# Token stage of a small vision tower: elementwise work on VectorE alone, no turn by DMA, and the partition halves as 64-row matmul tiles

## The chip, the cores and the metric

One core of a Trainium2 chip. The time is that of one execution on the device, in microseconds (us). The engines of a core are TensorE (PE in the profile; PEld is its weight loads), VectorE (DVE), ScalarE (ACT), GpSimd (POOL) and SyncE (SP). Each has its own instruction stream, and they wait for each other by semaphores.

## The reference, cut to what matters

The program computes a tower of two layers (attention and a mixture of experts in each) on 8 images of 257 tokens of width 256. The change lies in what makes the 256 tokens of each image, a state-space kernel:

```python
dt = jnp.exp(log_dt)                          # (256,)
A = -jnp.exp(inv_A_real) + 1j * A_imag        # (256, 64)
dtA = A * dt[:, None]
dA = (1.0 + dtA / 2) / (1.0 - dtA / 2)
C_term = C * B[None]                          # C: (8, 256, 64), the input x; B: (256, 64)
V = jnp.exp(jnp.log(dA)[:, :, None] * jnp.arange(256))
K = 2.0 * jnp.einsum('chn,hnl->chl', C_term, V).real      # (8, 256, 256)
```

For each of the 256 positions `h` it is a complex product over `n` = 64 terms, between `C * B` for 8 images and the powers `dA ** l`, l = 0 to 255. All of it is f32.

## The kernel before

The program (class `Tower`) is written engine by engine, in stages. Between two stages stands a barrier: every engine drains, adds one to `stage_done` and waits for all five (L354, L349). Within a stage each engine has a function `sp`, `act`, `pool`, `dve` or `pe`, run in the order in which it is written; no scheduler moves anything. A wait of an engine on its own earlier result (`own.wait()`) is explicit.

Stage 1, `load_constants`: SyncE issues the loads of `s4_small` (B, A and dt), of the constants `cst`, of C (`s4_c`) in four transfers of 64 partitions each (L387), of the class token into `X`, and a write of zeroes over `rows_in` in DRAM. It then waits until `s4_small`, `cst` and the class token are in.

Stage 2, `s4_tokens`, is the token stage. A power is split as `dA ** l = dA ** (32 a) * dA ** j`, with a = 0 to 7 and j = 0 to 31. The table `u` holds `dA ** j` (real and imaginary part), the table `gs` holds `2 B dA ** (32 a)` (real part, imaginary part with the sign turned, and the first negated). The token values are then matmuls over partitions: weights `u` (32 columns j), moving data the products `C * gs` (8 images x 8 values of a = 64 columns).

- Layout: partition p is term p % 64, of one of two halves of the positions: partitions 0 to 63 hold positions 0 to 127 and partitions 64 to 127 hold 128 to 255. The free axis holds the 128 positions of a half.
- VectorE computes `dA` (L520 to L557). The tables are then built by VectorE for the first 88 of the 128 columns (`S4_DVE = 88`) and by GpSimd for the other 40: levels of 1, 2, 4 and 8 powers (L452 to L455), three squarings (L465 to L470), three levels of `gs` (L477 to L480), and the level of 15 powers.
- Turn by DMA: real and imaginary part of one position have to lie on different partitions, so that one matmul of 128 rows sums both. SyncE and ScalarE issue four DMAs that copy `gs` into `gp` (L422) and four that copy `u` into `v` (L426), each moving 64 partitions.
- Products (`products`, L495): 8 blocks of 32 positions; in each, 8 TENSOR_TENSOR of 128 x 512 elements, for 4 groups `t` of 8 positions and 2 values `m`. VectorE makes five of them and GpSimd three (`ON_POOL`). A block waits until TensorE is done with the block two before it (`k_ready`).
- TensorE (L599): per block 64 matmuls of 128 rows, 32 weight columns and 64 moving columns, to four column tiles (PSUM partitions 32 t) in turn. For f32 a matmul stands in the trace as two weight loads and two matmul records, called two passes below.
- VectorE turns the results from PSUM into `X` by 32 x 32 transposes (L569), 8 of them after the sixth block of products and 8 at the end.

The next stage, the layer norm, begins on VectorE with L695, on GpSimd with memsets (L764) and on SyncE with the loads of the attention weights.

Of the kernel before, what the change touches and what calls it, by code (L numbers as in the profile page):

```python
# [18 lines left out]
ACT = mybir.ActivationFunctionType  # L19
# [23 lines left out]
S4_DVE = 88  # L43
# [105 lines left out]
class Tower:  # L149
# [75 lines left out]
    def memory_s4(self, s):  # L225
        sb = self.sb
        self.s4_small = sb(s, "s4_small", [P, 5, P])
        self.s4_tmp = sb(s, "s4_tmp", [P, 8, P])
        self.s4_sq = sb(s, "s4_sq", [P, 3, 2, P])
        self.s4_c = sb(s, "s4_c", [P, 2, NB, 2 * P])  # L230
        self.s4_u = sb(s, "s4_u", [P, 2, P, 32])
        self.s4_v = sb(s, "s4_v", [P, 2 * P, 32])
        self.s4_gs = sb(s, "s4_gs", [P, 3, P, 8])
# [144 lines left out]
    def load_constants(self):  # L378
        A, X = self.A, self.X
        cls_loaded, cleared = self.sem("cls_loaded"), self.sem("cleared")  # L380

        def sp(e):
            e.dma_start(self.s4_small[:], A["s4_small"]).then_inc(self.loaded, 16)
            e.dma_start(self.cst[:], A["consts"]).then_inc(self.loaded, 16)
            for r in range(2):
                for g in range(2):
                    e.dma_start(self.s4_c[64 * r:64 * r + 64, :, :, P * g:P * g + P], A["s4_c"][64 * g:64 * g + 64]).then_inc(self.s4_loaded, 16)  # L387
            e.wait_ge(cleared, 2)
            e.dma_start(X[0:NB, NT - 1, :], A["cls"].to_broadcast([NB, D])).then_inc(cls_loaded, 16)
# [4 lines left out]
            e.wait_ge(self.loaded, 32)  # L394
            e.wait_ge(cls_loaded, 16)
# [7 lines left out]
    def s4_tokens(self):  # L403
# [4 lines left out]
        small, tmp, u, v, sq = self.s4_small, self.s4_tmp, self.s4_u, self.s4_v, self.s4_sq  # L408
        gs, gp, c, X = self.s4_gs, self.s4_gp, self.s4_c, self.X
        prod = self.s4_p[:].rearrange("p s m t q c a -> p (s m t q c a)").rearrange("p (m r h j) -> p m r h j", m=2, r=2, h=P)  # L410
        own_dve, own_pool = self.sem("s4_own_dve"), self.sem("s4_own_pool")
        ones, w_ready, g_ready, g_negated, u_ready = (self.sem(f"s4_{n}") for n in ("ones", "w_ready", "g_ready", "g_negated", "u_ready"))
        g_moved = self.sem("s4_g_moved")
        v_moved = [self.sem(f"s4_v_moved{g}") for g in range(2)]
        p_dve, p_pool, k_ready = self.sem("s4_p_dve"), self.sem("s4_p_pool"), self.sem("s4_k_ready")
        QB = 32 // S4_Q
        BLOCKS = 2 * QB
        ON_POOL = ((3, 0), (3, 1), (2, 1))

        def move_g(e, r):  # L420
            for g in range(2):
                e.dma_start(gp[64 * r:64 * r + 64, :, P * g:P * g + P], gs[64 * g:64 * g + 64, r:r + 2]).then_inc(g_moved, 16)  # L422

        def move_u(e, r):
            for g in range(2):
                e.dma_start(v[64 * r:64 * r + 64, P * g:P * g + P], u[64 * g:64 * g + 64, r]).then_inc(v_moved[g], 16)  # L426

        def sp(e):
            e.wait_ge(g_ready, 2)
            move_g(e, 0)  # L430
            e.wait_ge(u_ready, 2)
            move_u(e, 0)
            e.wait_ge(self.rows_cleared, 16)

        def act(e):
            e.wait_ge(g_ready, 2)
            e.activation(gs[:, 2], gs[:, 0], ACT.Copy, scale=-1.0).then_inc(g_negated, 1)
            e.wait_ge(g_negated, 1)
            move_g(e, 1)
            e.wait_ge(u_ready, 2)  # L440
            move_u(e, 1)

        def tables(e, own, a, z):

            def wide(x, shape):
                return x.to_broadcast([P, 2, z - a, shape])

            def level(n, count):
                t = prod[:, :, :, a:z, 0:count]
                own.wait()  # L450
                for m in range(2):
                    own.did(e.tensor_tensor(t[:, m], u[:, :, a:z, 1:count + 1], wide(u[:, m:m + 1, a:z, n:n + 1], count), ALU.mult))  # L452
                own.wait()
                own.did(e.tensor_tensor(u[:, 0, a:z, n + 1:n + 1 + count], t[:, 0, 0], t[:, 1, 1], ALU.subtract))
                return e.tensor_tensor(u[:, 1, a:z, n + 1:n + 1 + count], t[:, 0, 1], t[:, 1, 0], ALU.add)  # L455

            own.did(e.tensor_scalar(gs[:, 0, a:z, 0], small[:, 0, a:z], 2.0, None, ALU.mult))
            own.did(e.tensor_scalar(gs[:, 1, a:z, 0], small[:, 1, a:z], -2.0, None, ALU.mult))
            for n in (1, 2, 4, 8):
                own.did(level(n, n))  # L460

            re, im = u[:, 0, a:z, 16], u[:, 1, a:z, 16]
            for k in range(3):
                own.wait()
                own.did(e.tensor_tensor(prod[:, 0, 0, a:z, 0], re, re, ALU.mult))  # L465
                own.did(e.tensor_tensor(prod[:, 0, 1, a:z, 0], im, im, ALU.mult))
# [16 lines left out]
            level(16, 15).then_inc(u_ready, 1)

        def products(e, blk, mine, done):

            g, k = divmod(blk, QB)
            if blk >= 2:
                e.wait_ge(k_ready, blk - 1)
            for t, m in mine:  # L490
                h = P * g + 32 * t + S4_Q * k
                shape = [P, S4_Q, NB, 8]
                left = c[:, m, :, h:h + S4_Q].rearrange("p c q -> p q c").unsqueeze(3).to_broadcast(shape)
                right = gp[:, m, h:h + S4_Q].unsqueeze(2).to_broadcast(shape)
                last = e.tensor_tensor(self.s4_p[:, blk % 2, m, t], left, right, ALU.mult)  # L495
            last.then_inc(done, 1)

        def products_ready(e):
            e.wait_ge(self.s4_loaded, 64)
            e.wait_ge(u_ready, 2)  # L500
            e.wait_ge(g_moved, 64)

        def dve(e):
# [54 lines left out]
            own.wait()  # L558
            e.nop().then_inc(w_ready, 1)

            tables(e, own, 0, S4_DVE)
            products_ready(e)
# [1323 lines left out]
```

## Time and profile before

| what | us |
|---|---|
| median of 3 runs | 1707.09 |
| lowest and highest run | 1701.25, 1726.81 |
| the profiled execution, its own time | 1703.59 |
| its span, first to last instruction | 1701.8 |
| TensorE busy in the span | 1333.1 |
| VectorE busy in the span | 885.8 |
| token stage and loads ahead of it: first instruction of the next stage | 136.81 |

Times in the rows are counted from the start of the span. The span is 1.8 us shorter than the execution's time. Busy times say how much an engine did, not what the end waited for; that is read from the chain that ended last, which is followed back from the last instruction, at each step to what released it. Matmuls overlap, so many of them divided by the time from the first to the last give the time of one, not the mean duration.

### The profile page before, as it was taken

How to read it: one execution, taken by the hardware profiler on the slowest of the kernel's cores; microseconds unless marked ns; L12 is line 12 of the kernel's file. 1: busy time of each engine (PE TensorE's matmuls, PEld its weight loads, DVE VectorE, ACT ScalarE, POOL GpSimd, SP SyncE). 2: the span in 40 equal slices, each digit the busy share in tenths (PEclk: the TensorE clock that was granted, in tenths of full speed). 3: DMA queues.
4: the chain of work that ended last, by engine and by line, in shares of the span. 5: the costliest groups of instructions: out<-in, count | busy, mean ns of one | idle time of the engine just before them, and what ended most of it. 6: DMA issues, size and time to landing. Idle time of an engine off the chain costs nothing.

```text
span 1701.8 us, 30847 instructions
## 1 busy us (share of the span) xinstructions
PE 1333.1 (78%) x11341; PEld 1101.4 (65%) x11341; DVE 885.8 (52%) x1761; ACT 480.6 (28%) x897; POOL 682.2 (40%) x624
## 2 busy tenths in 40 slices
PE   0043988888745999999999999598999854989970
PEld 0042976666624989898989888496444633878970
DVE  6688555555166433333333345753776256545552
ACT  0001433333032322222222222232555121334420
POOL 4866320222234455555564034700133214464534
PEclk9985989999977999999999999596999976999995
DMA  6422000110023333333332012100011112354523
GB/s 189 99 52 65 2 1 3 29 30 29 27 75 99 115 100 100 106 102 103 103 109 70 13 44 60 38 2 1 17 43 31 28 35 83 101 157 135 156 63 112
DMA packets 68200, 115.90 MB, mean 68 GB/s; under 512 B 15264, under 2 KB 49180, under 8 KB 67676
## 3 DMA queue, kind: packets, MB, share of 16 engines
q0 software_dynamic: 21248, 62.74, 12.2%
q1 hardware_dynamic: 46364, 48.04, 9.5%
q10 hardware_dynamic: 448, 3.15, 0.8%
q8 instruction: 100, 1.64, 0.4%
q14 instruction: 40, 0.33, 0.1%
HBM read 80.52 MB, written 26.81 MB: 63 GB/s over the span
## 4 chain that ended last, share of the span: by engine, by line
PE 66%; DVE 12%; POOL 6%; SPq 4%; DMA 4%; issue 3%; ACT 3%; DVEq 0%; POOLq 0%; ACTq 0%
PE psAll L1544 22%; PE psAll L1572 13%; PE psAll L899 4%; PE psAll L1558 4%; SPq L874 4%; PE psAll L933 3%; PE psAll L952 3%; PE psAll L981 3%; PE psAll L1006 2%; DVE rows_a L714 2%; POOL rows_in L1640 2%; DVE s_p L495 2%; PE psAll L913 1%; ACT a_e L1095 1%; DVE a_nm L1212 1%
## 5 line engine op out<-in xcount | busy, mean ns | idle before, releaser
L1544 PE MATMUL psAll<-w_hi,e_x 128*128 x800 | 268.6, 401 | 9.4 <-issue 9.4
L1572 PE MATMUL psAll<-w_hi,e_hl 128*128 (+1 forms) x1368 | 270.7, 287 | 2.7 <-issue 1.6
L1572 PEld LDWEIGHTS psAll<-w_hi,e_hl 128*128 128x128 f32 x1368 | 222.4, 193 | 5.4 <-issue 3.3
L1212 DVE TENSOR_REDUCE a_nm<-psAll 128x2 f32<-128x482 f32 (+1 forms) x256 | 155.0, 669 | 75.5 <-PE psAll L933 75.5
L1572 PE MATMUL psAll<-w_lo,e_hl 128*128 (+1 forms) x684 | 194.2, 284 | 0.0
L1095 ACT ACTIVATE a_e<-psAll 128x512 f32<-128x512 f32 x256 | 135.5, 603 | 182.8 <-PE psAll L952 182.8
L1544 PEld LDWEIGHTS psAll<-w_hi,e_x 128*128 128x128 f32 x800 | 151.0, 189 | 39.2 <-issue 10.1
L1720 DVE TENSOR_TENSOR e_h<-e_act,psAll 128x512 f32<-128x512 f32 x114 | 78.3, 687 | 180.5 <-PE psAll L1544 172.9
L1544 PE MATMUL psAll<-w_lo,e_x 128*128 x400 | 156.9, 392 | 0.0
L1670 POOL TENSOR_TENSOR w_lo<-w_stage,w_hi 128x1024 fp32r<-128x1024 f32 x64 | 153.1, 2393 | 5.4
L1608 ACT ACTIVATE e_hl<-psAll 128x512 fp32r<-128x512 f32 x171 | 96.2, 596 | 173.3 <-PE psAll L1558 171.4
L1544 PE MATMUL psAll<-w_hi,x_hl 128*128 128x512 f32 x340 | 118.4, 415 | 19.9 <-DVEq L354 19.9
L1572 PEld LDWEIGHTS psAll<-w_lo,e_hl 128*128 128x128 f32 x684 | 131.8, 193 | 2.2
L1705 DVE TENSOR_TENSOR e_hl<-psAll,e_hl 128x512 fp32r<-128x512 f32 x171 | 112.4, 685 | 26.1 <-ACT e_hl L1608 25.9
L1688 POOL DMA_INDIRECT n_rows<-rows_out,where x68 | 65.4, 962 | 147.2 <-DMA rows_out<-e_y 95.3
L1668 POOL CAST w_hi<-w_stage 128x1024 fp32r<-128x1024 f32 x64 | 67.1, 1049 | 112.8 <-DVE e_y L1736 92.9
L1620 ACT ACTIVATE e_act<-psAll 128x512 f32<-128x512 f32 x114 | 68.1, 598 | 155.9 <-PE psAll L1544 155.9
L599 PE MATMUL psAll<-s_p,s_v 128*32 128x64 f32 x1024 | 24.4, 281 | 109.5 <-DMA s_v<-s_u 90.2
L1640 POOL DMA_INDIRECT rows_in<-n_rows,where x68 | 69.2, 1018 | 83.6 <-DVEq L354 63.4
L599 PEld LDWEIGHTS psAll<-s_p,s_v 128*32 128x32 f32 x1024 | 23.3, 153 | 110.4 <-issue 98.2
L1544 PEld LDWEIGHTS psAll<-w_hi,x_hl 128*128 128x128 f32 x340 | 67.4, 198 | 34.5 <-DVEq L354 20.6
L981 PE MATMUL psAll<-a_e,a_v_all 128*32 128x256 f32 x1024 | 69.4, 389 | 24.8 <-ACT a_e L1095 21.3
(254 smaller groups left out, 2510.5 us busy)
## 6 DMA issues: line engine op xcount, KB each, us to landing
w_stage<-in_ffn POOLq DMA_DIRECT2D x64, 512.0 KB, 4.1
e_rows<-rows_in SPq DMA_DIRECT2D x80, 128.0 KB, 3.1
rows_out<-e_y SPq DMA_DIRECT2D x80, 128.0 KB, 1.9
a_q<-a_mt SPq DMA_DIRECT2D x512, 0.5 KB
a_R<-inv_dram POOLq DMA_DIRECT2D x64, 128.0 KB, 2.8
w_stage<-in_ffn SPq DMA_DIRECT2D x16, 512.0 KB, 4.1
rows_in<-s_zero SPq DMA_DIRECT2D x1, 5120.0 KB, 18.4
s_c<-in_s_c SPq DMA_DIRECT2D x4, 512.0 KB, 8.7
```

The source lines that it names most:

```text
L874: e.dma_start(a_q[row:P:32, te, at:at + 32], self.a_mt[p:p + 4, n % 4]).then_inc(injected[n % 4], 16)
L981: m = e.matmul(SB[0][ROWS[r], 0:256], v_all[:, b, kt, 17 * h:17 * h + 32], self.a_e[:, n % 2, r, 256 * kt:256 * kt + 256], start=kt == 0, ...
L1095: e.activation(self.a_e[:, n % 2, r], SB[r], ACT.Exp).then_inc(S["exp"], 1)
L1212: e.tensor_reduce(self.a_nm[:, s, r:8:4], SA[r].rearrange("p (i k) -> p i k", k=256)[:, :, 0:NK], AX, ALU.max, negate=True).then_inc(S["ma ...
L1544: m = e.matmul(psS[:, bank, :], x(z, dt), w_of(a, PW * j + (PW // DT) * dt + 512 * c, 512), start=k == 0, stop=k == 2 * DT + 1)
L1572: m = e.matmul(psY[:, 0, 0:D], self.e_hl[:, z, at], w_of(a, O2 + D * (4 * c + f), D), start=c == 0 and f == 0 and k == 0, stop=c == HALVES ...
L1608: e.activation(self.e_hl[:, 0, 4 * b:4 * b + 4].rearrange("p f t -> p (f t)"), psT[:, b], ACT.Copy).then_inc(S["hhi"], 1)
L1620: e.activation(self.e_act[:, c], psS[:, c, :], ACT.Silu).then_inc(S["act"], 1)
L1640: e.indirect_dma_start(self.rows_in, bass.IndirectOffsetOnAxis(ap=self.where[0:m, j, n:n + 1], axis=0), self.n_rows[0:m, n, :], None).then ...
L1670: split.did(e.tensor_tensor(self.w_hl[L][1][:, slot, at], stage, self.w_hl[L][0][:, slot, at].bitcast(F32), ALU.subtract))
L1705: e.tensor_tensor(lo, psT[:, b], hi.bitcast(F32), ALU.subtract).then_inc(S["hlo"], 1)
L1720: e.tensor_tensor(self.e_h[:, c], self.e_act[:, c], psS[:, 2 + c, :], ALU.mult).then_inc(S["hraw"], 1)
```

## The change

- Loads: `s4_c` is loaded once, by one transfer of 128 partitions, ahead of `cst`. SyncE ends stage 1 when `s4_small` is in; `cst` and the class token are awaited by SyncE in the token stage, before its end.
- The tables are built by VectorE alone, for all 128 columns. A squaring has four instructions instead of five. GpSimd only sets the first column of `u`.
- No turn by DMA: `gp` and `v` are gone. Instead the real part of the complex product is summed over four streams of products instead of two: `STREAMS` names for each the part of C, the table of `gs` and the part of `u`. Each half of the partitions is a matmul of its own, of 64 rows.
- A block of products is now 8 positions of two groups `t` (with both halves of the partitions: 32 positions), four streams of two instructions, all eight on VectorE. There are again 8 blocks.
- TensorE: per block 128 matmuls of 64 rows, to four tiles in turn (two groups of columns, two halves of rows), accumulated over four streams.
- ScalarE loads its table ahead with one small instruction and then negates one table of `gs`.
- All 16 transposes into `X` come after the last block.

The diff, cut to what is spoken of:

```diff
-        self.s4_v = sb(s, "s4_v", [P, 2 * P, 32])
-        self.s4_gp = sb(s, "s4_gp", [P, 2, 2 * P, 8])
-        self.s4_p = sb(s, "s4_p", [P, 2, 2, 4, S4_Q, NB, 8])
+        self.s4_p = sb(s, "s4_p", [P, 2, 4, 2, S4_Q, NB, 8])
...
-            e.dma_start(self.s4_small[:], A["s4_small"]).then_inc(self.loaded, 16)
+            e.dma_start(self.s4_small[:], A["s4_small"]).then_inc(small_loaded, 16)
+            e.dma_start(self.s4_c[:], A["s4_c"]).then_inc(self.s4_loaded, 16)
             e.dma_start(self.cst[:], A["consts"]).then_inc(self.loaded, 16)
-            for r in range(2):
-                for g in range(2):
-                    e.dma_start(self.s4_c[64 * r:64 * r + 64, :, :, P * g:P * g + P], A["s4_c"][64 * g:64 * g + 64]).then_inc(self.s4_loaded, 16)
             e.wait_ge(cleared, 2)
-            e.dma_start(X[0:NB, NT - 1, :], A["cls"].to_broadcast([NB, D])).then_inc(cls_loaded, 16)
+            e.dma_start(X[0:NB, NT - 1, :], A["cls"].to_broadcast([NB, D])).then_inc(self.loaded, 16)
...
-            e.wait_ge(self.loaded, 32)
-            e.wait_ge(cls_loaded, 16)
+            e.wait_ge(small_loaded, 16)
...
         def sp(e):
-            e.wait_ge(g_ready, 2)
-            move_g(e, 0)
-            e.wait_ge(u_ready, 2)
-            move_u(e, 0)
+            e.wait_ge(self.loaded, 32)
             e.wait_ge(self.rows_cleared, 16)
...
-                own.did(e.tensor_tensor(prod[:, 1, 0, a:z, 0], re, im, ALU.mult))
+                own.did(e.scalar_tensor_tensor(sq[:, k, 1], re, 2.0, im, ALU.mult, ALU.mult))
                 own.wait()
-                own.did(e.tensor_tensor(sq[:, k, 0, a:z], prod[:, 0, 0, a:z, 0], prod[:, 0, 1, a:z, 0], ALU.subtract))
-                own.did(e.tensor_scalar(sq[:, k, 1, a:z], prod[:, 1, 0, a:z, 0], 2.0, None, ALU.mult))
+                own.did(e.tensor_tensor(sq[:, k, 0], prod[:, 0, 0, :, 0], prod[:, 0, 1, :, 0], ALU.subtract))
...
+        STREAMS = ((0, 0, 0), (1, 1, 0), (0, 1, 1), (1, 2, 1))
+        BLOCKS = 2 * (32 // S4_Q)
...
+        def where(blk):
+
+            k, th = divmod(blk, 2)
+            return S4_Q * k, (2 * th, 2 * th + 1)
+
+        def products(e, blk):
+            q, ts = where(blk)
             if blk >= 2:
                 e.wait_ge(k_ready, blk - 1)
-            for t, m in mine:
-                h = P * g + 32 * t + S4_Q * k
-                shape = [P, S4_Q, NB, 8]
...
+            for n, (m, kind, _) in enumerate(STREAMS):
+                for j, t in enumerate(ts):
+                    h = slice(32 * t + q, 32 * t + q + S4_Q)
+                    shape = [P, S4_Q, NB, 8]
+                    left = c[:, m, :, h].rearrange("p c q -> p q c").unsqueeze(3).to_broadcast(shape)
+                    last = e.tensor_tensor(self.s4_p[:, blk % 2, n, j], left, gs[:, kind, h].unsqueeze(2).to_broadcast(shape), ALU.mult)
+            last.then_inc(p_ready, 1)
...
+            tables(e, own)
+            e.wait_ge(negated, 1)
+            e.wait_ge(self.s4_loaded, 16)
+            for blk in range(BLOCKS):
+                products(e, blk)
+            e.wait_ge(k_ready, BLOCKS)
+            for b in range(NB):
+                for g in range(2):
                     src = self.psAll[:, 4 * g:4 * g + 4].rearrange("p n (q c a) -> p c a (n q)", q=8, c=NB)[:, b]
                     e.transpose(X[:, 2 * b + g].rearrange("p (a j) -> p a j", a=8), src)
...
         def pe(e):
             e.wait_ge(ones, 2)
             for blk in range(BLOCKS):
...
+                e.wait_ge(p_ready, blk + 1)
+                first, ts = where(blk)
                 for q in range(S4_Q):
-                    for m in range(2):
-                        for t in range(4):
-                            at = S4_Q * k + q
-                            last = e.matmul(self.psAll[32 * t:32 * t + 32, 4 * g + at // 8, 64 * (at % 8):64 * (at % 8) + 64],
-                                            v[:, P * g + 32 * t + at, :], self.s4_p[:, blk % 2, m, t, q].rearrange("p c a -> p (c a)"),
-                                            start=(m == 0), stop=(m == 1))
+                    for n, (_, _, r) in enumerate(STREAMS):
+                        for j, t in enumerate(ts):
+                            for g in range(2):
+                                at, rows = first + q, slice(64 * g, 64 * g + 64)
+                                last = e.matmul(self.psAll[32 * t:32 * t + 32, 4 * g + at // 8, 64 * (at % 8):64 * (at % 8) + 64],
+                                                u[rows, r, 32 * t + at, :], self.s4_p[rows, blk % 2, n, j, q].rearrange("p c a -> p (c a)"),
+                                                start=(n == 0), stop=(n == 3))
                 last.then_inc(k_ready, 1)
```

How the instructions stand now. On TensorE, at the start of the token stage before (a row is an instruction or a run of equal ones, with the semaphores it waits for):

```order
L599 MATMUL psAll<-s_p,s_v 32x64 [waits s4_p_dve,s4_v_moved0,s4_p_pool,s4_ones,stage_done]
L599 MATMUL psAll<-s_p,s_v 32x64 x63
L599 MATMUL psAll<-s_p,s_v 32x64 [waits s4_p_pool,s4_p_dve]
L599 MATMUL psAll<-s_p,s_v 32x64 x63
L599 MATMUL psAll<-s_p,s_v 32x64 [waits s4_p_pool,s4_p_dve]
```

and at the same place in the changed kernel, where L562 is the matmul:

```order
L562 MATMUL psAll<-s_p,s_u 32x64 [waits s4_p_ready,s4_ones,stage_done]
L562 MATMUL psAll<-s_p,s_u 32x64 x127
L562 MATMUL psAll<-s_p,s_u 32x64 [waits s4_p_ready]
L562 MATMUL psAll<-s_p,s_u 32x64 x127
L562 MATMUL psAll<-s_p,s_u 32x64 [waits s4_p_ready]
```

Between two waits of TensorE stand 128 matmuls where 64 stood; there are eight such blocks in both.

On VectorE, from the end of the tables to the layer norm, before (L477 to L480 are the last level of `gs`, L452 to L455 the level of 15 powers, L495 the products, L569 the transposes):

```order
L477 TENSOR_TENSOR s_p<-s_gs,s_sq 128x2x88x4 x2
L479 TENSOR_TENSOR s_gs<-s_p 128x88x4
L480 TENSOR_TENSOR s_gs<-s_p 128x88x4
L452 TENSOR_TENSOR s_p<-s_u 128x2x88x15 x2
L454 TENSOR_TENSOR s_u<-s_p 128x88x15
L455 TENSOR_TENSOR s_u<-s_p 128x88x15
L495 TENSOR_TENSOR s_p<-s_c,s_gp 128x512 x30
L569 STREAM_TRANSPOSE X<-psAll 128x256 x8
L495 TENSOR_TENSOR s_p<-s_c,s_gp 128x512 x10
L569 STREAM_TRANSPOSE X<-psAll 128x256 x8
L695 BN_STATS n_stat<-X 128x6 x17
```

and in the changed kernel, where the same work has the lines L459 to L462, L435 to L438, L482 and L550:

```order
L459 TENSOR_TENSOR s_prod<-s_g,s_sq 128x256x4 x2
L461 TENSOR_TENSOR s_g<-s_prod 128x128x4
L462 TENSOR_TENSOR s_g<-s_prod 128x128x4
L435 TENSOR_TENSOR s_prod<-s_u 128x256x15 x2
L437 TENSOR_TENSOR s_u<-s_prod 128x128x15
L438 TENSOR_TENSOR s_u<-s_prod 128x128x15
L482 TENSOR_TENSOR s_p<-s_c,s_g 128x512 x64
L550 STREAM_TRANSPOSE X<-psAll 128x256 x16
L658 BN_STATS n_stat<-X 128x6 x17
```

The table instructions are wider (128 columns for 88), the products are 64 for 40, and the first eight transposes have moved behind them.

On SyncE, the first stage and what it waits for at its end, before:

```order
L383 DMA s_small<-in_s_small 128x640
L384 DMA cst<-in_consts 128x670
L387 DMA s_c<-in_s_c 64x16x128 x4
L389 DMA X<-in_cls 8x256 [waits cleared]
L392 DMA rows_in<-s_zero 128x40x256
L349 ISA [waits cls_loaded,loaded,stage_done]
```

and in the changed kernel:

```order
L382 DMA s_small<-in_s_small 128x640
L383 DMA s_c<-in_s_c 128x2048
L384 DMA cst<-in_consts 128x670
L386 DMA X<-in_cls 8x256 [waits cleared]
L389 DMA rows_in<-s_zero 128x40x256
L348 ISA [waits small_loaded,stage_done]
```

One issue of `s_c` stands where four stood, and the stage's last wait is on `small_loaded` alone.

## Rows read from the trace of the kernel before

**Rows 1.** Chain that ended last, first 200 us: start us, us, what

```profile
7.63 7.13 DMA X<-in_cls
14.87 0.71 DVE s_tmp L520
...
73.08 16.96 DMA s_v<-s_u
...
127.65 6.26 PE psAll L599 x256
...
136.81 5.65 DVE n_stat L695 x17
```

**Rows 2.** Timeline of SyncE's queue, first 10 us: start us, us, instruction

```profile
0.75 0.42 SPq L383 DMA_DIRECT2D s_small<-in_s_small  x1
...
1.68 5.91 SPq L387 DMA_DIRECT2D s_c<-in_s_c  x4
7.63 2.09 SPq L389 DMA_DIRECT2D X<-in_cls  x1
```

**Rows 3.** DMA issues of the first 200 us: KB each, median us to landing

```profile
s_small<-in_s_small SPq DMA_DIRECT2D x1, 320.0 KB, 2.9
```

**Rows 4.** Timeline of VectorE, pieces: start us, us, instruction, count, idle before

```profile
17.50 3.18 DVE L531 SCALAR_TENSOR_TENSOR s_tmp<-s_tmp 128x256 f32<-128x256 f32 x7
...
25.41 0.25 DVE L457 TENSOR_SCALAR s_gs<-s_small 128x88 f32<-128x88 f32 x1
...
25.86 0.95 DVE L452 TENSOR_TENSOR s_p<-s_u 128x176 f32<-128x176 f32 x2
...
77.64 11.87 DVE L495 TENSOR_TENSOR s_p<-s_c,s_gp 128x512 f32<-128x512 f32 x10 [13.22 <-DMA s_gp<-s_gs]
...
117.59 2.75 DVE L569 STREAM_TRANSPOSE X<-psAll 128x256 f32<-128x256 f32 x8
...
128.12 2.48 DVE L495 TENSOR_TENSOR s_p<-s_c,s_gp 128x512 f32<-128x512 f32 x4
```

**Rows 5.** Tables' stretch: us; busy (count) of PE, PEld, DVE, ACT, POOL; clock; DMA

```profile
25.41:64.45 39.04, 0.00 (x0) 0.00 (x0) 38.15 (x49) 0.00 (x0) 37.35 (x44) 1.00 0.05 19
```

**Rows 6.** Timeline of TensorE's loads (PEld) and matmuls (PE) in the token stage

```profile
90.21 5.56 PEld L599 LDWEIGHTS psAll<-s_p,s_v 128*32 128x32 f32 x222 [90.21 <-issue]
...
97.56 0.75 PE L599 MATMUL psAll<-s_p,s_v 128*32 128x64 f32 x35 [1.64 <-issue]
...
100.96 3.64 PE L599 MATMUL psAll<-s_p,s_v 128*32 128x64 f32 x128 [2.65 <-DVE s_p L495]
...
106.88 1.99 PE L599 MATMUL psAll<-s_p,s_v 128*32 128x64 f32 x128 [2.27 <-DVE s_p L495]
...
114.73 5.25 PEld L599 LDWEIGHTS psAll<-s_p,s_v 128*32 128x32 f32 x220 [6.02 <-issue]
...
120.15 0.59 PEld L599 LDWEIGHTS psAll<-s_p,s_v 128*32 128x32 f32 x36 [0.17 <-issue]
```

**Rows 7.** Stretches with the granted clock (the third from last), columns as in rows 5

```profile
100.90:104.80 3.90, 3.64 (x128) 3.40 (x128) 3.90 (x5) 0.00 (x0) 2.69 (x3) 0.50 0.02 4
106.80:109.00 2.20, 1.99 (x128) 1.83 (x128) 2.20 (x3) 0.00 (x0) 2.20 (x2) 1.00 0.03 7
...
114.70:119.10 4.40, 4.34 (x164) 4.37 (x168) 4.40 (x10) 0.00 (x0) 0.60 (x1) 0.50 0.02 4
```

**Rows 8.** The page: instructions of each engine; packets and MB of TensorE's instruction queue

```profile
PE 1333.1 (78%) x11341; PEld 1101.4 (65%) x11341; DVE 885.8 (52%) x1761; ACT 480.6 (28%) x897; POOL 682.2 (40%) x624
...
q8 instruction: 100, 1.64, 0.4%
```

**Rows 9.** DMA rates of 90.2 to 134.1 us in 40 equal slices (slice 0 first)

```profile
GB/s 239 194 194 179 15 0 0 0 15 0 0 0 15 0 0 0 0 15 0 0 0 0 0 0 15 0 0 0 0 0 15 0 0 0 0 0 15 0 0 15
```

**Rows 10.** TensorE's groups by form, whole span: busy us, mean ns of one, idle before

```profile
L981 PE MATMUL psAll<-a_e,a_v_all 128*32 128x256 f32 x1024 | 69.4, 389 | 24.8 <-ACT a_e L1095 21.3 <-DVE a_y L1225 0.6
...
L1006 PE MATMUL psAll<-a_wo,a_y 128*128 128x256 f32 x256 | 59.6, 393 | 9.0 <-DVE X L1249 9.0
```

More of the change, by code:

```diff
@@ L42 @@
 S4_Q = 8
-S4_DVE = 88
 EPS = 1e-5
@@ L403, in s4_tokens @@
     def s4_tokens(self):
[L408 to L426, printed above, removed]
+        small, tmp, u, sq = self.s4_small, self.s4_tmp, self.s4_u, self.s4_sq
@@ L433, in sp @@
             e.wait_ge(self.rows_cleared, 16)
         def act(e):
[L436 to L446, printed above, removed]
+            e.wait_ge(ones, 2)
+            e.activation(self.s4_warm[:], u[:, 0, 0, 0:1], ACT.Copy)
@@ L448, in level, with pool, tables, wide @@
+            e.wait_ge(g_ready, 1)
+            e.activation(gs[:, 2], gs[:, 0], ACT.Copy, scale=-1.0).then_inc(negated, 1)
+        def pool(e):
+            e.memset(u[:, 0, :, 0:1], 1.0).then_inc(ones, 1)
+            e.memset(u[:, 1, :, 0:1], 0.0).then_inc(ones, 1)
+        def tables(e, own):
+            def wide(x, n):
+                return x.to_broadcast([P, 2, P, n])
             def level(n, count):
-                t = prod[:, :, :, a:z, 0:count]
+                t = prod[:, :, :, :, 0:count]
@@ L457, in tables @@
-            own.did(e.tensor_scalar(gs[:, 0, a:z, 0], small[:, 0, a:z], 2.0, None, ALU.mult))
-            own.did(e.tensor_scalar(gs[:, 1, a:z, 0], small[:, 1, a:z], -2.0, None, ALU.mult))
+                own.did(e.tensor_tensor(u[:, 0, :, n + 1:n + 1 + count], t[:, 0, 0], t[:, 1, 1], ALU.subtract))
+                own.did(e.tensor_tensor(u[:, 1, :, n + 1:n + 1 + count], t[:, 0, 1], t[:, 1, 0], ALU.add))
+            own.did(e.tensor_scalar(gs[:, 0, :, 0], small[:, 0], 2.0, None, ALU.mult))
@@ L480, in tables @@
-                own.did(e.tensor_tensor(gs[:, 1, a:z, n:2 * n], t[:, 0, 1], t[:, 1, 0], ALU.subtract))
+                own.did(e.tensor_tensor(gs[:, 0, :, n:2 * n], t[:, 0, 0], t[:, 1, 1], ALU.add))
+                own.did(e.tensor_tensor(gs[:, 1, :, n:2 * n], t[:, 0, 1], t[:, 1, 0], ALU.subtract))
             own.wait()
             e.nop().then_inc(g_ready, 1)
-            level(16, 15).then_inc(u_ready, 1)
-        def products(e, blk, mine, done):
-            g, k = divmod(blk, QB)
+            level(16, 15)
@@ L488, in products @@
+            own.wait()
+        def where(blk):
[3 more added lines that the diff above has]
+            q, ts = where(blk)
             if blk >= 2:
                 e.wait_ge(k_ready, blk - 1)
-            for t, m in mine:
-                h = P * g + 32 * t + S4_Q * k
-                shape = [P, S4_Q, NB, 8]
-                left = c[:, m, :, h:h + S4_Q].rearrange("p c q -> p q c").unsqueeze(3).to_broadcast(shape)
-                right = gp[:, m, h:h + S4_Q].unsqueeze(2).to_broadcast(shape)
-                last = e.tensor_tensor(self.s4_p[:, blk % 2, m, t], left, right, ALU.mult)
@@ L557, in dve @@
             own.did(e.scalar_tensor_tensor(u[:, 1, :, 1], zi, 2.0, omz, ALU.mult, ALU.mult))
[L558 to L562, printed above, removed]
-            mine = [(t, m) for t in range(4) for m in range(2) if (t, m) not in ON_POOL]
-            def into_x(g):
-                e.wait_ge(k_ready, QB * (g + 1))
-                for b in range(NB):
+            tables(e, own)
[6 more added lines that the diff above has]
+                for g in range(2):
                     src = self.psAll[:, 4 * g:4 * g + 4].rearrange("p n (q c a) -> p c a (n q)", q=8, c=NB)[:, b]
                     e.transpose(X[:, 2 * b + g].rearrange("p (a j) -> p a j", a=8), src)
-            for blk in range(BLOCKS):
-                products(e, blk, mine, p_dve)
-                if blk == QB + 1:
-                    into_x(0)
-            into_x(1)
-        def pool(e):
-            own = Own(e, own_pool)
-            e.memset(u[:, 0, :, 0:1], 1.0).then_inc(ones, 1)
-            e.memset(u[:, 1, :, 0:1], 0.0).then_inc(ones, 1)
-            e.wait_ge(ones, 2)
-            e.wait_ge(w_ready, 1)
-            tables(e, own, S4_DVE, P)
-            products_ready(e)
-            for blk in range(BLOCKS):
-                products(e, blk, ON_POOL, p_pool)
         def pe(e):
```

41 lines of the change are left out of this document (17 added, 24 removed).

## The prediction

> **What bounds the kernel now.** I read the chain that ended last first. In its first 137 us, the token stage, the work goes from one engine or queue to the next: SyncE waits for the landing of `X<-in_cls` until 14.76, VectorE and GpSimd share the tables, the turn by DMA takes 16.96 us (from 73.08), then come VectorE's products and TensorE's last 6.3 us (from 127.65), and the next stage starts at 136.81 [rows 1]. SyncE's issues show why the first wait is long: four `s_c` issues take 5.91 us, and the one of `X` behind them 2.09 [rows 2], while `s_small`, all that the arithmetic needs, had landed 2.9 us after its issue [rows 3]. The timeline of VectorE gives its prices [rows 4]: a dependent chain of seven 256-element steps takes 3.18 us (0.454 a step: 0.267 at an element per 1.04 ns, and 0.19 on top). Four 512-element products with GpSimd idle take 2.48 us, a pitch of 0.60 (0.533 and 0.065 on top); ten, most of them beside GpSimd's products, take 11.87. So the sharing costs a product up to 1 us. The tables stretch is 39.04 us with both engines busy for 37 to 38 [rows 5].
>
> Last I read TensorE's bursts, since the change doubles their instructions. A matmul is here two passes, each a weight load and a matmul (1024 of each for 512). A pass takes 3.64/128 = 28.4 ns at the granted clock of 0.50 (1.2 GHz) and 1.99/128 = 15.5 ns at 1.00 (2.4 GHz) [rows 6, 7]. In both bursts of two blocks that run on without a wait, the loads stop once, for no wait of their own: after 222 of 256, until 97.56, and after 220 of 256, until 120.15 ("issue") [rows 6]. Between the two stops lie 512 passes less a few missing records. Instructions come in packets, 100 in the run of 1.64 MB for 11,341 loads and 11,341 matmuls [rows 8], so one holds about 128 passes with what stands between; 512 passes are four packets. The strip of DMA rates over 90.2 to 134.1 (slices of 1.1 us, each "15" a packet) has packets in the slices just ahead of both stops (slice 4, to 95.7, and slice 24, to 117.6) and eight in all for eight blocks of 128 passes [rows 9]. I read: TensorE holds the packet it is in and the next, asks for one more when it crosses into the next, and stops if that is not there when it crosses again.
>
> **The change part by part.** All times are on the profiled span.
>
> *Start.* One load is awaited, landing at 0.75 + 2.9 = 3.65 [rows 2, 3]; with the stage's barrier VectorE starts at 3.8 instead of 14.87. `s_c` as one transfer of whole rows, `cst`, `X` and the zeroes go on beside 50 us of VectorE work and cost nothing; if SyncE were held in an issue again it would be 2 to 3 us more.
>
> *Front.* From 14.87 to 25.41 are 10.5 us [rows 1, 4], unchanged but for one stop: 10.4, so 14.2.
>
> *Tables, all 128 columns on VectorE.* Elements: levels 6 x 128 x 30 = 23,040, squares 12 x 128 = 1,536, the `gs` levels 6 x 128 x 7 = 5,376, scalings 256: 30,208, at 1.04 ns 31.5 us. On top, per level two independent and two dependent starts, 0.51: eight levels 4.1, three squarings 1.5. Short runs: the first two L452 took 0.95 for 176 elements each [rows 4] where this model gives 0.6, so I add 1.5. Together 38.6, and products start at 53.1 with the handover. From the other side, the measured 39.04 for 88 columns scaled by 128/88 is 56.8, 18 us more. I take the low end, since GpSimd, with which the 39.04 were shared, now stands idle, and with it idle the products ran at the model's 0.60 [rows 4].
>
> *Turn by DMA.* Its 16.96 us and the DMA of `gp` go. ScalarE's negation hides beside the last level (12.5 us).
>
> *Products.* 64 instead of 40 on VectorE, at 0.60: 8 x 0.60 = 4.8 us a block, 38.4 in all. First block ready at 57.9.
>
> *TensorE.* 1024 matmuls of 64 rows in place of 512 of 128: 2048 passes. Side by side work of tiles shows for four column tiles: 69.4/1024 = 68 ns a pass of 256 columns [rows 10], against 59.6/256 = 233 untiled. Column and row tiles at once, as here, stand in no row; I take 15.5 and 28.4 as before. By speed alone a block is 256 x 15.5 = 4.0 us, less than 4.8. But it is two packets of instructions. The first 222 passes are there at the start; cold for about 4.4 us, as a burst was at 114.7 to 119.1 [rows 7], they end at 63.3, when the packet asked for at 60 is just in. 1826 passes remain, 14 more packets and 34 passes. What a packet costs when each is late: from the crossing (128 passes before the stop, about 117.3) to 120.15 are 2.85 us, more by whatever the sequencer runs ahead; two packets in the strip are never closer than three slices, 3.3 us, mostly four, 4.4 [rows 9]. I take 3.4, near the shortest distance seen. 63.4 + 14 x 3.4 + 0.5 = 111.5. At 1.2 GHz 128 passes take 3.6, so the clock adds little on top.
>
> The Trainium skill has a rule against this (TensorE: Matmul & The Clock Gate, "Back-to-back issue gap": start to start never below about 25 ns). By it the passes alone would take 51.2 us and the time would be 1681; the 15.5 ns of the trace say no such floor holds here.
>
> *Turn into X.* 16 transposes after the last block instead of 8: 2.9 (from 133.9, TensorE's end, to 136.81) and 8 more at 2.75/8 [rows 1, 4] is 5.6. Stage end 117.1 instead of 136.81: 19.7 less. What follows is untouched and only moves. 1703.59 - 19.7 = 1683.9. The profiled execution lies 3.5 below the median of the runs and 2.3 above the fastest; I forecast 1685.
>
> **The rivals.**
> A, the forecast: packets of instructions set the token stage, 1685 (1676 to 1698 for 2.85 to 4.4 us a packet).
> B, VectorE sets it: the two stops were something else, or packets come sooner when asked for steadily. Then 53.1 + 38.4 + 1.5 (first block cold) + 4.0 (last block) + 5.6 = 102.6, a gain of 34.2: 1669. For it: one stop is only 0.17 us, and the other followed heavy DMA traffic. Against: both stand at the same place of a multiple of four packets. The Trainium skill would have it so (Runtime: NRT & Kernel Launch, "Instruction fetch mechanics": 2048 instructions held by TensorE, the refill mostly hidden); the stops after some 444 say that it held two blocks of 256.
> C, slower than before: after a stop the next packet is asked for late. After 97.56 the next comes in slice 8 (99.0 to 100.1), after 120.15 in slice 30 (123.1 to 124.2) [rows 9], so from packet to packet 4.4 to 6.6. With 5.5 the stage ends at 63.4 + 77 + 0.5 + 5.6 = 146.5: 1713, and it is slower from 4.8 us a packet on. Against: in both cases TensorE soon stood in a wait for VectorE (100.96, 127.65), which may be what held the request; after the change it seldom waits so.
> D: half-row tiles don't run side by side. At 233/4 = 58 ns a pass (estimate from the untiled row) 2048 passes take 119 us: 1749. Two side by side would give 29 ns, 3.7 us a packet, which the packets hide nearly. Against: rows 10.
>
> **How the numbers follow.** A 0.60, B 0.18, C 0.16, D 0.04, the rest 0.02. 2% is about what a measurement of this kernel can tell from no change; 2% below 1707 is 1673. Faster by over 2% takes half of B and a sliver of A: 0.11. Slower by over 2% is D: 0.05. Within: 0.84. The range 1667 to 1709 holds A with both bounds of a packet and of the tables (1702), B, and the near part of C.
>
> **What would show it.** VectorE's first step at about 3.8; products from about 53 with 0.68 us each; TensorE's L562 in pieces of 128 passes with stops named "issue", and instruction packets every 3.4 us, 108 in the run; VectorE then idle for `k_ready`; the next stage at 117. Wrong if L562 runs through in blocks that wait for VectorE (B), if packets are 5 us apart (C), or if passes are over 30 ns at 2.4 GHz (D); if the tables take over 45 us, VectorE's own speed was misjudged.

## The result and the profile after

| | before | changed |
|---|---|---|
| median, us | 1711.89 (12 runs) | 1695.23 (12 runs) |
| lowest and highest, us | 1701.25, 1726.81 | 1688.24, 1704.43 |
| profiled execution, us | 1703.59 | 1689.44 |
| its span, us | 1701.8 | 1687.6 |
| first instruction of the next stage (layer norm), us | 136.81 | 121.69 |

The ratio is 0.9897 (95%: 0.9861 to 0.9934): a gain of 1%, within 2% as forecast, and 10 us short of the forecast median. The span is 14.2 shorter; the token stage gained 15.1, and 0.9 was given back behind it. That the time lies in the forecast's range says little by itself, since rival B's 1669 lay in it too; what carries the forecast are the token stage's own rows. All times below are read from profiled executions, mostly the time at which the layer norm begins, since only the token stage was changed.

The start of the chain that ended last, in order of time (start us, us, what), which answers to [rows 1]:

```profile
0.75 2.96 DMA s_small<-in_s_small
3.75 0.71 DVE s_tmp L502
...
53.42 4.92 DVE s_p L482 x8
58.47 7.56 PE psAll L562 x346
66.03 1.34 issue
67.37 1.99 PE psAll L562 x128
69.36 1.48 issue
...
94.08 3.38 PE psAll L562 x128
97.82 2.07 PE psAll L562 x128
99.89 1.39 issue
...
115.41 0.73 PE psAll L562 x34
116.16 1.77 DVE X L550 x5
117.93 3.68 DVEq L353
121.69 5.65 DVE n_stat L658 x17
```

The landing of `X` and the turn of u are gone from the chain. From 58.47 to 116.16 it runs on TensorE and on "issue", where before the turn (16.96), two stretches of VectorE's products and two of TensorE stood.

SyncE's queue, first 10 us (as [rows 2]), with an issue in 0.4 us where the four of `s_c` took 5.91:

```profile
0.75 0.42 SPq L382 DMA_DIRECT2D s_small<-in_s_small  x1
1.24 0.41 SPq L383 DMA_DIRECT2D s_c<-in_s_c  x1
1.69 0.43 SPq L384 DMA_DIRECT2D cst<-in_consts  x1
2.16 0.38 SPq L386 DMA_DIRECT2D X<-in_cls  x1
```

VectorE's timeline (start us, us, instruction, count, idle before), as [rows 4]:

```profile
14.44 1.08 DVE L435 TENSOR_TENSOR s_prod<-s_u 128x256 f32<-128x256 f32 x2
...
53.42 9.72 DVE L482 TENSOR_TENSOR s_p<-s_c,s_g 128x512 f32<-128x512 f32 x16
64.88 4.91 DVE L482 TENSOR_TENSOR s_p<-s_c,s_g 128x512 f32<-128x512 f32 x8 [1.74 <-PE psAll L562]
...
95.34 4.90 DVE L482 TENSOR_TENSOR s_p<-s_c,s_g 128x512 f32<-128x512 f32 x8 [3.62 <-PE psAll L562]
...
116.16 5.42 DVE L550 STREAM_TRANSPOSE X<-psAll 128x256 f32<-128x256 f32 x16 [9.22 <-PE psAll L562]
```

A product takes 0.61 (9.72/16). VectorE waits for TensorE ahead of each of the last six blocks, so it isn't what bounds the stage.

TensorE's timeline in the same columns, as [rows 6]; ten more pieces of 128 lie in the gap:

```profile
58.47 7.56 PE L562 MATMUL psAll<-s_p,s_u 64*32 64x64 f32 x350 [58.47 <-DVE s_p L482]
67.37 1.99 PE L562 MATMUL psAll<-s_p,s_u 64*32 64x64 f32 x128 [1.34 <-issue]
70.84 1.88 PE L562 MATMUL psAll<-s_p,s_u 64*32 64x64 f32 x128 [1.48 <-issue]
74.85 1.99 PE L562 MATMUL psAll<-s_p,s_u 64*32 64x64 f32 x128 [2.13 <-issue]
...
115.41 0.71 PE L562 MATMUL psAll<-s_p,s_u 64*32 64x64 f32 x34 [1.47 <-issue]
```

After the first 350 passes each piece has exactly 128. At full clock it runs 1.9 to 2 us (15.5 ns a pass), then TensorE stands in "issue" for another 1.3 to 2.1. From 91.3 to 98 the granted clock was 0.50 (1.2 GHz), by the row of that stretch (columns as in [rows 5]):

```profile
91.30:98.00 6.70, 4.98 (x192) 4.50 (x186) 3.08 (x6) 0.00 (x0) 0.00 (x0) 0.50 0.02 5
```

The piece at 94.08 took 3.38 there, and the next began at 97.82, 3.74 after it, no later than after a piece at full clock (3.46 to 4.01). TensorE's own speed didn't count.

Instructions' packets on the page, as [rows 8]; 8 more than the 100 before, for 1024 more passes, 128 each:

```profile
q8 instruction: 108, 1.77, 0.4%
```

The DMA rates of 60 to 116 us in 40 slices of 1.4 us, as [rows 9]. A "12" is a packet, and apart from them nothing moves: 15 in 56 us, every second or third slice.

```profile
GB/s 12 0 0 12 0 0 12 0 12 0 0 12 0 0 12 0 12 0 0 12 0 0 12 0 0 12 0 12 0 0 12 0 12 0 0 12 0 12 0 0
```

The same rates from 66 to 76 us in 40 slices of 0.25 us show where a packet stands beside the pieces that began at 67.37, 70.84 and 74.85:

```profile
GB/s 0 0 0 0 0 0 0 0 0 66 0 0 0 0 0 0 0 0 0 0 0 0 0 0 0 66 0 0 0 0 0 0 0 0 0 0 0 0 0 0
```

The first packet is moved at 68.4, 1.0 after its piece began, and the next piece begins 2.4 later. Over the 13 packets of the steady part it is 1.0 to 1.6 and then 2.3 to 2.9. So the transfer itself is a small part of the wait.

### The profile page after: what moved, and what is told of

It reads as the page before. It is cut to its first block, busy times and chain, and to the rows that moved or that the text cites. A ratio compares the mean times of both kernels' runs of the same rounds, so it can differ in the third digit from the quotient of the medians.

```text
span 1687.6 us, 32814 instructions
## 1 busy us (share of the span) xinstructions
PE 1348.3 (80%) x12365; PEld 1115.2 (66%) x12365; DVE 878.8 (52%) x1782; ACT 481.2 (29%) x898; POOL 599.8 (36%) x551
## 4 chain that ended last, share of the span: by engine, by line
PE 69%; DVE 13%; issue 5%; POOL 4%; SPq 3%; ACT 3%; DMA 3%; DVEq 0%; ACTq 0%; POOLq 0%
PE psAll L1507 22%; PE psAll L1535 14%; PE psAll L862 4%; PE psAll L1521 4%; PE psAll L896 3%; PE psAll L915 3%; PE psAll L944 3%; SPq L837 3%; PE psAll L969 3%; PE psAll L562 2%; DVE rows_a L677 2%; POOL rows_in L1603 2%; ACT a_e L1058 2%; PE psAll L876 1%; DVE a_nm L1175 1%
## 5 line engine op out<-in xcount | busy, mean ns | idle before, releaser
L562 PE MATMUL psAll<-s_p,s_u 64*32 64x64 f32 x2048 | 35.7, 235 | 80.4 <-DVE s_p L482 58.5
L1603 POOL DMA_INDIRECT rows_in<-n_rows,where x68 | 68.4, 1006 | 83.2 <-DVEq L353 63.1
L562 PEld LDWEIGHTS psAll<-s_p,s_u 64*32 64x32 f32 x2048 | 33.2, 119 | 82.7 <-issue 82.7
```

Of the source, the lines that this page charges most:

```text
L562: last = e.matmul(self.psAll[32 * t:32 * t + 32, 4 * g + at // 8, 64 * (at % 8):64 * (at % 8) + 64], u[rows, r, 32 * t + at, :], self.s4_p ...
L1603: e.indirect_dma_start(self.rows_in, bass.IndirectOffsetOnAxis(ap=self.where[0:m, j, n:n + 1], axis=0), self.n_rows[0:m, n, :], None).then ...
```

## The experiments

In the expectations P stands for the forecast (packets of instructions set the pace), V for VectorE and T for TensorE's own work. Experiments 2, 3 and 4 compute only part of the sum, or a wrong one, and are single runs (1696.12, 1678.76 and 1721.2 us); only their token stage is used.

**1. The start alone.** The kernel before with only the start changed (`s_c` issued in the token stage):

```diff
-            e.wait_ge(self.loaded, 32)
-            e.wait_ge(cls_loaded, 16)
+            e.wait_ge(small_loaded, 16)
```

> The kernel before with the start of the change alone: SyncE waits for s_small only, the four loads of s_c are issued at the head of the token stage. It asks how much of the gain is the start. Additive theory: VectorE starts at 3.8 instead of 14.9 and all that follows moves by 11.1, the layer norm at 125.7, time 0.9935 of before; so the rest of the change (no turn by DMA, VectorE alone, half-row tiles) brought only 4 us. Rival: the loads now collide with something and the layer norm comes later than 127.

VectorE's timeline at the end of the stage:

```profile
121.69 2.77 DVE L569 STREAM_TRANSPOSE X<-psAll 128x256 f32<-128x256 f32 x8 [3.09 <-PE psAll L599]
124.58 5.65 DVE L695 BATCH_NORM_STATS2 n_stat<-X 128x6 f32<-128x256 f32 x17
```

The layer norm begins at 124.58, 12.2 earlier than before; median 1694.6, ratio 0.9942 (0.9883 to 1.0002), so in the whole time the gain isn't clear of noise. Of the 12.2, 11.1 are the earlier start; another 0.9 is the turn, 16.02 us here for 16.96. Against the 121.69 of the changed kernel, all the rest of the change (no turn, no sharing, four streams) is worth 2.9 us.

**2. Shorter matmuls, as many.** The changed kernel, where three streams of four move 16 columns instead of 64:

```diff
-    ... 64 * (at % 8):64 * (at % 8) + 64], ...
+    w = 64 if n == 0 else 16
+    ... 64 * (at % 8):64 * (at % 8) + w], ...
```

> The changed kernel, but three of the four streams move 16 columns instead of 64 (so three quarters of the sums are left out for 48 of 64 columns); the instructions of TensorE are as many as before. Theory P (instruction packets set TensorE's pace in the token stage): nothing changes, pieces of 128 passes every 3.7 us, the layer norm starts at 121.7 within 1 us. Rival T (the array, its half-row tiles and their streaming set the pace): 112 instead of 256 columns a set, so a block falls from 7.2 us to about 3.2, VectorE's 4.9 us a block take over, and the layer norm starts at about 102.

TensorE's timeline:

```profile
58.53 3.93 PE L563 MATMUL psAll<-s_p,s_u 64*32 64x64 f32 x222 [58.53 <-DVE s_p L482]
63.72 2.25 PE L563 MATMUL psAll<-s_p,s_u 64*32 64x16 f32 x128 [1.27 <-issue]
67.46 2.33 PE L563 MATMUL psAll<-s_p,s_u 64*32 64x16 f32 x128 [1.49 <-issue]
```

The layer norm begins at 121.29: nothing gained, as P has it. The test decides nothing against T, since the passes got no shorter (2.25/128 = 17.6 ns on the mean, three of four with 16 columns). What it adds is the first stop. The first 222 passes took 17.7 ns each instead of 26, and TensorE stopped after 222 instead of 350: it came to the end of the second packet before the third was there. It had crossed into the second after 94 passes, at 58.53 + 94 x 0.0177 = 60.2, and went on at 63.72, 3.5 after that. In the steady part it went on 3.74 after it had crossed (63.72 to 67.46). The crossing at 60.2 is reckoned at an even pace; the packet was moved at 61.2, and TensorE went on 2.5 after that, as in the changed kernel.

**3. Half the matmuls, all the products.**

```diff
+    if n < 2:
         last = e.matmul(...)
```

> The changed kernel with the matmuls of two of the four streams left out (half of the sum is missing), all 64 products still made. Theory P: eight packets for eight blocks, 3.7 us a block, less than VectorE's 4.9, so VectorE sets the pace: products end at about 92, the layer norm starts at 99.5 to 101.5. Rival T gives the same here, so this run decides only together with e2_short; a rival by which VectorE's products or the waits between the two engines set the pace expects no gain.

TensorE's and VectorE's timelines of this kernel:

```profile
58.41 3.64 PE L563 MATMUL psAll<-s_p,s_u 64*32 64x64 f32 x128 [58.41 <-DVE s_p L482]
63.14 1.99 PE L563 MATMUL psAll<-s_p,s_u 64*32 64x64 f32 x128 [1.09 <-DVE s_p L482]
...
53.36 38.62 DVE L482 TENSOR_TENSOR s_p<-s_c,s_g 128x512 f32<-128x512 f32 x64
...
100.58 5.65 DVE L659 BATCH_NORM_STATS2 n_stat<-X 128x6 f32<-128x256 f32 x17
```

VectorE makes its 64 products without a stop, TensorE waits for it, no "issue" is left, and the layer norm begins at 100.58, 21.1 earlier. One packet to a block of 4.8 us isn't felt; two are.

**4. Half the products, all the matmuls.** TensorE reads the products of two streams twice.

```diff
-            for n, (m, kind, _) in enumerate(STREAMS):
+            for n, (m, kind, _) in enumerate(STREAMS[:2]):
...
-    ... self.s4_p[rows, blk % 2, n, j, q] ...
+    ... self.s4_p[rows, blk % 2, n % 2, j, q] ...
```

> The changed kernel with VectorE making only the products of streams 1 and 2 (32 instead of 64), which TensorE reads twice; the matmuls are all there, so the values are wrong in half of the sum. Theory P: only the first block comes earlier, by 2.4 us, and the layer norm starts at 119.3. Rival V (VectorE and the hand-over of blocks set the pace): a block falls by 2.4 us, 16 us or more in all, to 105 or less.

The layer norm begins at 120.61, 1.1 earlier, with half of VectorE's 39 us of products taken away. V has fallen. TensorE began 2.4 earlier, as expected (56.02), but its 13 pieces of 128 took 3.82 each (64.65 to 114.32) where the changed kernel's took 3.70; so 1.1 was left where 2.4 was expected. In experiment 2 it is 3.66: the time of a packet isn't the same in every run. TensorE's pieces have the form of the changed kernel's (two of them; then the layer norm):

```profile
64.65 1.99 PE L562 MATMUL psAll<-s_p,s_u 64*32 64x64 f32 x128 [1.20 <-issue]
68.11 1.88 PE L562 MATMUL psAll<-s_p,s_u 64*32 64x64 f32 x128 [1.47 <-issue]
...
120.61 5.65 DVE L658 BATCH_NORM_STATS2 n_stat<-X 128x6 f32<-128x256 f32 x17
```

The whole of this run took 1721.2 us. Its span is 31.8 longer than the changed kernel's, and 28 of that lie between the layer norm and the group of 96 matmuls in the attention stage (120.61 to 463.11, against 121.69 to 436.16), with the same 2595 matmul records but a granted clock of 0.81 there, against 0.90. Why the clock was lower isn't known.

**5. A quarter of the matmuls for two more additions.** In one of the two groups of a block VectorE adds the products two by two: 10 instructions and 96 matmuls in a block (a packet and a half), the full result.

```diff
+            own.wait()
+            for n in (0, 2):
+                into = self.s4_p[:, blk % 2, n, 0]
+                last = e.tensor_tensor(into, into, self.s4_p[:, blk % 2, n + 1, 0], ALU.add)
```

> The changed kernel, but of one of the two position groups of a block VectorE adds the two products that meet the same weights, so a block has 10 VectorE instructions and 96 matmuls (1.5 packets) instead of 8 and 128. Theory P: VectorE 6.1 us a block, TensorE 1.5 x 3.7 = 5.6; products end near 102, the layer norm starts at 111 to 114, 8 to 10 us ahead of the changed kernel. Rival T (array time): the position group with four streams still takes as long on its tiles, TensorE stays at 7.2 us a block, and with VectorE's additions the layer norm comes at 121 or later.

VectorE's timeline at the end of the stage:

```profile
113.63 5.65 DVE L666 BATCH_NORM_STATS2 n_stat<-X 128x6 f32<-128x256 f32 x17
```

Layer norm at 113.63; median 1679.89, ratio 0.9886 (0.9815 to 0.9958). That interval holds the changed kernel's 0.9897, so the gain is shown in the stage and not in the whole time. More work on the engine that P says is not the bound, and 8.1 us less.

**6. The turn kept, everything on VectorE.** The kernel of experiment 1 with `S4_DVE = P` and `ON_POOL = ()`: tables and products on VectorE, with the turn by DMA and 512 matmuls of 128 rows.

```diff
-S4_DVE = 88
+S4_DVE = P
...
-        ON_POOL = ((3, 0), (3, 1), (2, 1))
+        ON_POOL = ()
```

> The kernel before, with the changed kernel's start and with all tables and products on VectorE, but with the turn by DMA and the 512 matmuls of 128 rows kept: half the TensorE instructions of the changed kernel, eight packets for the products instead of sixteen. If packets of instructions set the changed kernel's pace (P), this one is ahead of it although the 17 us of the turn of u stand on its path: tables to about 53, turn to 70, two blocks of products made meanwhile, six more at 4.9 us to about 101, the last block's matmuls and eight transposes 5 to 6: layer norm at 106 to 112, against 121.7 in the changed kernel, and about 0.984 of the kernel before. If it was something in this order of work that held the changed kernel and not the number of instructions, the turn comes on top of it: layer norm at 130 or later.

Its chain that ended last, with the turn in it, and TensorE's timeline behind the turn (two fences):

```profile
54.57 15.00 DMA s_v<-s_u
79.01 14.54 DVE s_p L497 x24
96.23 9.62 DVE s_p L497 x16
110.84 5.65 DVE n_stat L689 x17
```

```profile
69.82 5.22 PE L593 MATMUL psAll<-s_p,s_v 128*32 128x64 f32 x222 [69.82 <-DMA s_v<-s_u]
77.70 4.21 PE L593 MATMUL psAll<-s_p,s_v 128*32 128x64 f32 x162 [2.66 <-issue]
...
105.89 1.99 PE L593 MATMUL psAll<-s_p,s_v 128*32 128x64 f32 x128 [1.19 <-DVE s_p L497]
```

The layer norm begins at 110.84, 10.9 before that of the changed kernel, with 15 us of turn on the path. Ratio 0.9819 (0.9746 to 0.9893), whose interval overlaps the changed kernel's. Part of this gain doesn't reach the end of the profiled run: its span of 1684.2 is only 3.4 shorter. A mark in the attention stage (the group of 96 matmuls in its chain) comes 429.91 - 110.84 = 319.1 after the layer norm, in the changed kernel 436.16 - 121.69 = 314.5. In 40 us of that stage (from 99 after the start of the layer norm) the granted clock was 0.66, against 0.79 in the changed kernel; why isn't known. The rows of this kernel and of the changed one:

```profile
210.00:250.00 40.00, 33.42 (x265) 24.26 (x266) 16.04 (x33) 9.28 (x17) 0.00 (x0) 0.66 0.01 2
```

```profile
220.80:260.80 40.00, 33.21 (x312) 24.82 (x312) 18.75 (x37) 9.81 (x18) 0.00 (x0) 0.79 0.01 2
```

**7. One matmul for both halves.** ScalarE writes the powers beside each other, each masked with zeroes for the other half of the partitions (and the positions are dealt to the halves in groups of 32). One matmul of 128 rows and 64 weight columns then does what two of 64 rows did: no turn, 64 matmuls in a block, one packet. The full result.

```diff
-                            for g in range(2):
-                                last = e.matmul(self.psAll[32 * t:32 * t + 32, ...], u[rows, r, 32 * t + at, :], self.s4_p[rows, ...])
+                            last = e.matmul(self.psAll[64 * j:64 * j + 64, ...], um[:, r, 32 * t + at].rearrange("p g j -> p (g j)"), self.s4_p[:, ...])
```

> The changed kernel with half the matmuls and nothing left out: ScalarE writes copies of u in which the other half of the partitions is zero, side by side, so one matmul of 128 rows and 64 weight columns gives both halves (64 matmuls a block, one packet); the host lays positions out by alternate groups of 32. Theory P: TensorE 3.5 to 3.7 us a block at 2.4 GHz, VectorE 4.9 sets the pace, the layer norm starts at 100 to 103, 20 us ahead of the changed kernel and 0.978 to 0.982 of before. Rival T: two column tiles with weight loads of 64 columns take 48 ns a pass or more, 6.2 us a block, and the layer norm comes at 112 or later; at 1.2 GHz it would be 6.8 us a block.

TensorE's and VectorE's timelines:

```profile
59.18 9.99 PE L584 MATMUL psAll<-s_p,s_um 128*64 128x64 f32 x256 [59.18 <-DVE s_p L504]
70.53 3.95 PE L584 MATMUL psAll<-s_p,s_um 128*64 128x64 f32 x128 [1.36 <-DVE s_p L504]
75.35 3.95 PE L584 MATMUL psAll<-s_p,s_um 128*64 128x64 f32 x128 [0.86 <-DVE s_p L504]
...
65.48 29.00 DVE L504 TENSOR_TENSOR s_p<-s_c,s_g 128x512 f32<-128x512 f32 x48 [1.63 <-PE psAll L584]
...
104.14 5.65 DVE L681 BATCH_NORM_STATS2 n_stat<-X 128x6 f32<-128x256 f32 x17
```

A pass costs twice as much (3.95/128 = 31 ns), as it would with two tiles side by side instead of four (not tested apart), and yet the stage is 17.6 us shorter: no "issue", VectorE sets the pace. It came a microsecond later than the 100 to 103 expected; the first two blocks took 9.99 (39 ns a pass) on a TensorE that had stood idle, and VectorE waited 1.63 for them. T has fallen too: at full clock 1024 passes of 31 ns are as much work for TensorE as 2048 of 15.5, and the stage is 17.6 shorter. Median 1674.52, ratio 0.9808 (0.9759 to 0.9856).

**8. The same kernel again,** in more rounds:

> The masked kernel again, in more rounds, to measure its gain better. Layer norm at 104.1 as in its first run; time 0.981 of the kernel before within 0.003, so 0.99 of the changed kernel.

Layer norm at 104.27, median 1678.58 (6 runs), ratio 0.9804 (0.9742 to 0.9867). It beats the kernel before by about 2% (1.3 to 2.6). Against the changed one 0.9804/0.9897 makes about 0.9%; the two ratios come from different sets of runs, and their intervals touch (0.9867 and 0.9861).

## Why the prediction was right

**The forecast's mechanism holds.** The stage is set by the arrival of TensorE's instructions. Experiment 3 takes away half of them with all of VectorE's work left and wins 21.1 us; experiment 4 takes away half of VectorE's products with all instructions left and wins 1.1. Experiments 5 and 7 make the same result with fewer instructions and win 8.1 and 17.6, although 5 gives VectorE more to do and in 7 a pass takes twice as long. The packets' transfers fit: one to each piece of 128, 2.3 to 2.9 before TensorE goes on. What the experiments don't separate is whether the count of instructions or their bytes matters; here the two go together.

**The terms.** *Start:* 3.8 forecast, 3.75 measured. *Front:* tables from 14.2, first level at 14.44. *Tables:* products from 53.1, measured 53.42; the 56.8 us of the other bound, scaled from the shared tables, was far off. Alone, VectorE takes 38.98 for 128 columns (14.44 to 53.42). For 88 that makes an estimate of 27 if all of it scales, and 29 if the prediction's 7.1 for starts and short runs don't; so some 10 to 12 of the 39.04 in [rows 5] were the price of sharing. *Products:* 0.60, measured 0.61 (one of them lasts 0.685 and overlaps the next, which is the 0.68 of the signs); first block done at 57.9, TensorE starts at 58.47. *A pass of a half-row tile:* 15.5 ns, measured 15.5. *Packets:* 108, measured 108. *Turn into X:* 5.6, measured from 116.16 to 121.69, 5.5.

**The term that was mis-sized** is the packet: "I take 3.4, near the shortest distance seen." From the piece at 67.37 to the one at 115.41 are 13 of them in 48.04, 3.70 each (3.46 to 4.01). Thirteen times 0.30 is 3.9 of the 4.6 us by which the stage ended late (121.69 for 117.1); 0.6 came from the start of TensorE's products.

The prediction misread the strip in [rows 9]: the distances of its eight packets are 4, 4, 5, 7, 6, 6 and 3 slices, not "mostly four", and as TensorE there also waited for VectorE, they can't give the time of a packet asked for without a pause. I leaned to the 2.85 between a crossing and a stop's end. The other stop of the kernel before gives 4.9 (crossing after 94 of 221 passes in 5.68, at 92.7, to 97.56), so I took the shorter of two unlike values. A third burst of two blocks, from 127.65, ran on without a stop: its packet was moved at 130.3 and first needed some 3 us later. The 2.85 was short ahead of the transfer: its packet was moved at 117.5, 0.2 after the crossing, and TensorE went on 2.5 after that, while in the changed kernel 1.0 to 1.6 pass ahead of the transfer. "More by whatever the sequencer runs ahead" stood in the prediction, and the 3.4 allowed 0.55 for it.

The 3.5 and 3.74 of experiment 2 point to what the period is: the time from crossing into a packet to the next one being usable. No two packets are moved closer than 3.4 in the steady part, as if TensorE asked for one at a time; when it starves, period and this time are then the same.

**From 1683.9 to 1695.** The forecast on the profiled execution was 1683.9, measured 1689.44: 4.6 from the stage, 0.9 given back behind it. The rest is the choice of a center: I added 1.1 to come from the profiled execution to the median, but over 12 runs the medians lie 5.8 (changed) and 8.3 (before) above the profiled executions.

**The rivals.** *B,* VectorE sets it, 102.6: fell with experiment 4 and with the waits in VectorE's timeline. It is what happens once a block is one packet: 100.58 in experiment 3. So the Trainium skill's rule (Runtime: NRT & Kernel Launch, "Instruction fetch mechanics": TensorE holds 2048 instructions and the refill is mostly hidden) is contradicted here: TensorE stood still after 222 and 350 passes, two or three packets, and then every 128. *C,* late requests at 5.5 a packet: no distance in the steady part is above 4.01. A longer one does exist for the first packet behind the turn, from the crossing after 94 passes to the restart: 4.9 before, 5.3 in experiment 1 (with 5.39 us for its first 221 passes, 80.5 to 85.83) and 5.7 in experiment 6 (72.0 to 77.70). The added time lies ahead of the transfer: in experiments 1 and 6 the packet was moved at 83.3 and 75.2, and TensorE went on 2.5 later in both. The last large transfers of the turn ran until 82.3 and 74.0; whether they held the packet up wasn't tested. *D,* tiles one after another: fell with 15.5 ns a pass. The "Back-to-back issue gap" of the Trainium skill (TensorE: Matmul & The Clock Gate), 25 ns from start to start, doesn't hold either; had it held, though, it would have changed nothing, since the packets leave 29 ns a pass.

**Where the gain went.** The start gave 12.2 of 15.1. The 17 us turn and the sharing with GpSimd were removed as well, and that is worth something: experiment 6 removes the sharing alone and gains 124.58 - 110.84 = 13.7 over experiment 1. GpSimd's 40 columns were what the turn of u waited for: they end at 61.98 in experiment 1, VectorE's 88 at 53.35, and all 128 on VectorE at 54.54. TensorE starts 8.4 earlier for it (69.82 for 78.23), and the other 5.3 are won behind that. But the way in which the turn was avoided, two half-row matmuls for one, doubles TensorE's instructions, and this gave back more than the turn had cost: experiment 6, with the turn, is 10.9 ahead of the changed kernel. Experiment 7 has neither the turn nor the doubled instructions: it is 6.7 ahead of experiment 6, which is what avoiding the turn was worth there, and 17.6 ahead of the changed kernel.

## What to carry to other kernels

Small matmuls have a price besides their passes: here, where blocks followed each other without a pause, every 128 passes (64 f32 matmuls of 64 columns) cost 3.7 us on the mean (3.46 to 4.01) however fast TensorE ran, so count the instructions that a block issues and set them against the time in which its data is made. When a rearrangement of data is replaced by more matmuls, price the instructions too; a wider matmul on data with zeroes in it, twice the passes' time and half the instructions, was the better trade. And a single wait at the start that no arithmetic needs can be worth more than all the reworking behind it: price the parts of a change apart.

## What was not expected of the hardware

- Where three passes of four moved 16 columns, the mean pass (17.6 ns) was no shorter than where all moved 64 (15.5 ns), with four tiles in turn in both. In that run the clock row gives 1.00 throughout, but it gives 1.00 for the first microseconds of the changed kernel too, where a pass took 26 ns; what the clock was is therefore not known from it.
- Matmuls of 64 rows and 32 columns at four places (two halves of rows, two groups of columns) run side by side as well as four column tiles of 128 rows do: 15.5 ns in both.
- The next packet of instructions was usable 3.5 to 4.0 us after TensorE had begun on the one before, with nothing else on the DMA queues; the last 2.3 to 2.9 of that come after the transfer.
- Sharing elementwise work with GpSimd cost more than it gave: with tables and products on VectorE alone and nothing else altered the stage is 13.7 us shorter (experiments 1 and 6).
